# A transformer layer with a small conditional network: second norm's threshold by a Heron step, prepared marks, first norm's variance in two operations, side columns stored early, padded products and filler products

## The diff under test

- Second norm (`threshold`, `refine` in place of `newton2`, `h_norm`): ScalarE takes the root straight from the sums of squares, with scale and bias. With s that root and v the variance, the threshold is s/4 + v/(4s) minus the negated mean, four VectorE operations from the root on. The refined reciprocal root, which scales the output, is finished later, between the marks.
- Marks (`weigh_marks`): before the threshold exists, the larger of columns 1 and 2 is taken, and the smaller of that and column 0. One comparison with the threshold then gives the active rows. The masks are made after the running sum.
- First norm's variance (`u_var`, `u_var_sum`): one product over four tiles and one sum, in place of four products with a running sum each. The banks of PSUM are joined into one tensor for it.
- GpSimd prepares the two operator columns before it makes the output's scale and bias.
- Stores: columns 0 to 127 and 192 to 511 of groups 1 to 3 go out as soon as the tiles are scaled, columns 128 to 191 after their pass. Stores of groups 1 to 4: 3 * 4 + 1 in place of 4 + 3.
- Products with 64 or 32 contracted rows (`layer1`, the biases in `layer2`, `pick_w3`) now have 128, the added rows zero.
- Filler products on TensorE: `fill` in step s = 1 (2, 4 and 3 of 128 columns, fp32), `keep_busy` with 7 in place of 4.

```diff
-        bank = [ctx.enter_context(nc.psum_tensor(f"bank{n}", [P, 512], F32)) for n in range(8)]
+        u_ps = ctx.enter_context(nc.psum_tensor("u_ps", [P, 1024], F32))
+        bank = [u_ps[:, 0:512], u_ps[:, 512:1024]]
+        bank += [ctx.enter_context(nc.psum_tensor(f"bank{n}", [P, 512], F32)) for n in range(2, 8)]
...
-        b2_rows = sb("b2_rows", [KF, RW], F32R)
-        w3_rows = sb("w3_rows", [BLK, 3, RW])
+        b2_rows = sb("b2_rows", [P, RW], F32R)
+        w3_rows = sb("w3_rows", [P, 3, RW])
-        w_feat = sb("w_feat", [KF, 8, P], F32R)
+        w_feat = sb("w_feat", [P, 8, P], F32R)
-        featT = sb("featT", [KF, SLOTS], F32R)
+        featT = sb("featT", [P, SLOTS], F32R)
...
+            for g in range(1, G):
+                sp.wait_ge(o_scaled, g)
+                store(g, slice(0, OUT_LO))
+                store(g, slice(RES_END, D))
             sp.wait_ge(o_done, 1)
-            store(1, slice(0, D))
             sp.dma_start(out[:, 0, :], o_sb[0:BATCH, TPG, :]).then_inc(o_stored, 16)
-            store(2, slice(0, D))
-            sp.wait_ge(o_done, 2)
-            store(3, slice(0, D))
+            store(1, slice(OUT_LO, RES_END))
+            store(2, slice(OUT_LO, RES_END))
             sp.wait_ge(o_scaled, G)
             sp.wait_ge(last_scaled, 1)
             store(G, slice(0, OUT_LO))
             store(G, slice(RES_END, D))
+            sp.wait_ge(o_done, 2)
+            store(3, slice(OUT_LO, RES_END))
             sp.wait_ge(o_done, MAIN)
             store(G, slice(OUT_LO, RES_END))
...
             def sqrt2(g):
-                act.wait_ge(ve2_ready, g)
-                a.activation(sd2[:, 0:tiles(g)], ve2[:, 0:tiles(g)], ACT.Sqrt).then_inc(sd2_ready, 1)
+                act.wait_ge(h_squared, h_index(g, tiles(g) - 1) + 1)
+                after(act, thr_ready, g - 1)
+                a.activation(sd2[:, 0:tiles(g)], h_sq[:, own(g)], ACT.Sqrt, bias=eps_col[:, 0:1], scale=1.0 / D ** 3).then_inc(sd2_ready, 1)
...
+            for tile in (w_feat, b2_rows, featT):
+                ins = v.memset(tile[KF:P].bitcast(F32), 0.0)
+            ins.then_inc(pads_zeroed, 1)
...
-                for c in range(TPG):
-                    ins = v.scalar_tensor_tensor(q_prod[:, c, :], u_tile(c)[:, NS:NS + F], 1.0 / D, x_in[:, g - 1, c, :],
-                                                 ALU.mult, ALU.mult, accum_out=q_sum[:, c:c + 1])
-                ins.then_inc(var_summed, 1)
+                u_of_x = u_ps[:, :].rearrange("p (b n) -> p b n", b=2)[:, :, 0:2 * RG].rearrange("p b (k r) -> p b k r", k=2)
+                v.tensor_tensor(q_prod[:, :, :].rearrange("p (b k) f -> p b k f", b=2), u_of_x[:, :, :, NS:NS + F],
+                                x_in[:, g - 1, :, :].rearrange("p (b k) f -> p b k f", b=2), ALU.mult).then_inc(var_made, 1)
+
+            def u_var_sum(g):
+                dve.wait_ge(var_made, g)
+                v.reduce_sum(q_sum[:, :], q_prod[:, :, :], axis=AX.X).then_inc(var_summed, 1)
...
+            def threshold(g):
+                nt, T, mine = tiles(g), slice(0, tiles(g)), own(g)
+                dve.wait_ge(sd2_ready, g)
+                after(dve, scale_done, g - 1)
+                v.reciprocal(rs2[:, 0, T], sd2[:, T]).then_inc(root2[0], 1)
+                dve.wait_ge(root2[0], g)
+                dve.wait_ge(ve2_ready, g)
+                v.scalar_tensor_tensor(rs2[:, 1, T], ve2[:, T], HALF / 2, rs2[:, 0, T], ALU.mult, ALU.mult).then_inc(root2[1], 1)
+                dve.wait_ge(root2[1], g)
+                v.scalar_tensor_tensor(rs2[:, 2, T], sd2[:, T], HALF / 2, rs2[:, 1, T], ALU.mult, ALU.add).then_inc(root2[2], 1)
+                dve.wait_ge(root2[2], g)
+                dve.wait_ge(h_centre, g)
+                v.tensor_tensor(thr[:, T], rs2[:, 2, T], h_neg[:, mine], ALU.subtract).then_inc(thr_ready, 1)
+            def refine(g, k):
+                T = slice(0, tiles(g))
+                if k == 0:
+                    v.scalar_tensor_tensor(rs2[:, 3, T], rs2[:, 1, T], -1.0 / HALF, rs2[:, 0, T], ALU.mult, ALU.mult).then_inc(root2[3], 1)
+                else:
+                    dve.wait_ge(root2[3], g)
+                    v.scalar_tensor_tensor(rs2[:, 4, T], rs2[:, 3, T], 1.5, rs2[:, 0, T], ALU.add, ALU.mult).then_inc(root2[4], 1)
+            def weigh_marks(g):
+                nt, T, mine = tiles(g), slice(0, tiles(g)), own(g)
+                dve.wait_ge(h_added, h_index(g, nt - 1) + 1)
+                v.tensor_tensor(either[:, T, :], h1[:, mine, 1:2].to_broadcast([P, nt, 2]), h1[:, mine, 1:3], ALU.max).then_inc(either_done, 1)
+                dve.wait_ge(either_done, g)
+                v.tensor_tensor(pre[:, T, :], either[:, T, :], h1[:, mine, 0:1].to_broadcast([P, nt, 2]), ALU.min).then_inc(pre_done, 1)
...
-                v.tensor_tensor(marks[:, T, :], h1[:, mine, 0:3], thr[:, T].unsqueeze(2).to_broadcast([P, nt, 3]), ALU.is_gt
-                                ).then_inc(marks_done, 1)
-                for c in range(nt):
-                    ins = v.scalar_tensor_tensor(first_hit[:, c, :], h1[:, h_index(g, c), ALU_LO:ALU_LO + FIELDS * NIB],
-                                                 thr[:, c:c + 1], nib_w, ALU.is_gt, ALU.mult)
...
+                v.tensor_tensor(active[:, mine], pre[:, T, 1], thr[:, T], ALU.is_gt).then_inc(active_done, 1)
+                refine(g, 0)
                 dve.wait_ge(active_done, g)
                 run = slice(whole(pass_of(g)).start, mine.stop)
                 v.tensor_tensor_scan(active_sum[:, run], ones_row[:, 0:run.stop - run.start], active[:, run], 0.0, ALU.mult, ALU.add
                                      ).then_inc(sum_done, 1)
+                refine(g, 1)
+                v.tensor_tensor(masks[:, mine, 0], pre[:, T, 0], thr[:, T], ALU.is_gt).then_inc(add_marked, 1)
+                hits(0)
+                dve.wait_ge(add_marked, g)
+                v.tensor_tensor(masks[:, mine, 1], active[:, mine], masks[:, mine, 0].bitcast(F32), ALU.subtract).then_inc(masks_done, 1)
+                for c in range(1, nt):
+                    ins = hits(c)
+                ins.then_inc(hits_done, 1)
...
+            def fill(i, n):
+                pe_.wait_ge(h_added, i - 1)
+                for _ in range(n):
+                    t.matmul(ps_h[i % 2][:, 0:P], mean_ones[:, :], mean_ones[:, :], start=True, stop=True)
...
                 elif s == 1:
                     gather_group(1)
                     turn_selection(1, 1, 0)
+                    fill(h_index(e, 0), 2)
                     scan(e)
+                    fill(h_index(e, 0), 4)
                     hidden(e, 0)
                     for c in range(TPG):
                         embed(e + 1, c)
+                    fill(h_index(e, 1), 3)
                     count(g)
...
-                    keep_busy(4)
+                    keep_busy(7)
```

More of the change, by code:

```diff
@@ L36 @@
 HALF = 0.5
+ROW_CAP = 3e38
 OPC_ADD, ALU_LO, OP_START, NIB_A = 25, 16, 10, 0
@@ L78, in constants @@
     k[:, C_VAR:C_ROW] = wide.var(axis=1).reshape(8, P).T
-    k[:, C_ROW] = i < batch
+    k[:, C_ROW] = np.where(i < batch, ROW_CAP, -ROW_CAP)
     k[NFEAT - 1:PIPE_ROWS:NFEAT, C_ONE] = 1
@@ L138, in vit_layer @@
     PASSES = MAIN + len(more)
-    STORES = G + 3
+    STORES = 3 * G + 1
     which = list(range(1, MAIN + 1)) + [p for n, p, j in more]
@@ L164, in vit_layer @@
         var_pe = k_sb[:, C_VAR:C_ROW]
-        row_mask = k_sb[:, C_ROW:C_ONE]
+        row_cap = k_sb[:, C_ROW:C_ONE]
         ntri_bf = sb("ntri_bf", [P, P], BF16)
@@ L201, in vit_layer @@
         q_prod = sb("q_prod", [P, TPG, F])
+        eps_col = sb("eps_col", [P, 1])
         q_sum, ve1, sd1 = sb("q_sum", [P, TPG]), sb("ve1", [P, TPG]), sb("sd1", [P, TPG])
@@ L216, in vit_layer @@
         op_c, op_y = sb("op_c", [P, TPG + 1, 2]), sb("op_y", [P, TPG + 1, 2])
-        marks, both = sb("marks", [P, TPG + 1, 3]), sb("both", [P, TPG + 1, 2])
+        either, pre = sb("either", [P, TPG + 1, 2]), sb("pre", [P, TPG + 1, 2])
         masks = sb("masks", [P, ALL, 2], F32R)
@@ L269, in vit_layer @@
             sem(n) for n in ("h_ready", "h_added", "h_centre", "h_squared", "ve2_ready", "sd2_ready", "scale_done", "o_scaled"))
-        root2 = [sem(f"root2_{n}") for n in range(4)]
-        thr_step, thr_ready, marks_done, row_masked, both_done, masks_done, active_done, sum_done = (
-            sem(n) for n in ("thr_step", "thr_ready", "marks_done", "row_masked", "both_done", "masks_done", "active_done", "sum_done"))
+        root2 = [sem(f"root2_{n}") for n in range(5)]
+        thr_ready, either_done, pre_done, row_capped, add_marked, masks_done, active_done, sum_done = (
+            sem(n) for n in ("thr_ready", "either_done", "pre_done", "row_capped", "add_marked", "masks_done", "active_done", "sum_done"))
         hits_done, max_done, nib_done, op_step, op_done, op_hi, op_split, feat_done, rows_ready = (
@@ L445, in _ @@
             pool.wait_ge(wf_split, 1)
[L447 to L450, removed]
```

(50 more changed lines are left out.)

27 lines of the change are left out of this document (10 added, 17 removed).

## The computation

```
h = x @ W + position_table            # 16 x 1024 tokens, 29 features -> 512
h = concat(cls_tok, h)                # 1025 tokens
u = layernorm(h) @ B.T                # 128 states
s = decay_t * cumsum(u * min(1/decay_t, 1e6))     # along the tokens
h = h + s @ C.T
n = layernorm(h)                      # eps 1e-5
mark  = n[..., 0] > 0.5
m_add = mark & (n[..., 1] > 0.5)
m_sub = mark & ~(n[..., 1] > 0.5) & (n[..., 2] > 0.5)
# x_ge: per token, the first column > 0.5 in each of four fields of 16, and columns 105, 106 of n
y = where(m_add, net_a(x_ge), where(m_sub, net_s(x_ge), x_ge))   # three 160x160 layers, relu
out = n; out[..., 128:144] += 2*onehot(round(y0)); out[..., 144:160] += 2*onehot(round(y1))
out[..., 160] += carry                # each only where m_add or m_sub
h = h + out
```

## Where the time went without the edit

| | |
|---|---|
| median of 3 runs | 92.84 us (92.66 to 94.11) |
| the profiled execution: its own time | 91.7 us |
| its slowest core's span (core 1) | 89.8 us |
| spans of the eight cores | 86.1 to 89.8 us |
| granted TensorE clock, mean of each core | 0.916 (core 1) to 0.971 (core 2) |
| TensorE busy | 73.1 us (81%) |
| VectorE busy | 63.9 us (71%) |
| ScalarE busy | 39.9 us (44%) |
| GpSimd busy | 28.1 us (31%) |
| written to HBM | 4.20 MB |

### Its profile

The page is one execution under the profiler, slowest core; times in us unless marked ns, Lnnn a source line. Parts: engine busy times, 40 slices in busy tenths (PEclk is TensorE's granted clock), DMA queues, the critical chain, the costliest instruction groups (busy, mean ns, idle before and its releaser), DMA issues.

```text
span 89.8 us, 1407 instructions; the slowest of 8 cores (86.1 to 89.8 us)
## 1 busy us (share of the span) xinstructions
PE 73.1 (81%) x378; PEld 54.0 (60%) x378; DVE 63.9 (71%) x298; ACT 39.9 (44%) x91; POOL 28.1 (31%) x60
## 2 busy tenths in 40 slices
PE   5959959999999999797387999999988997994100
PEld 5859949998674895652364763755545774763000
DVE  0619997688678999999816999759995696925200
ACT  5120874100029462796045793877807860350000
POOL 5056000076007538569800528005280040000000
PEclk9999999999999999999755699999999858999955
DMA  1969999899999970001000000000008992019970
GB/s 31 160 112 246 376 360 237 124 154 274 234 279 367 216 168 5 1 0 4 0 7 0 0 4 0 0 0 4 0 0 276 289 303 78 0 51 362 313 221 6
DMA packets 10348, 11.82 MB, mean 132 GB/s; under 512 B 4638, under 2 KB 6430, under 8 KB 10336
## 3 DMA queue, kind: packets, MB, share of 16 engines
q1 hardware_dynamic: 10336, 11.69, 49.3%
HBM read 7.49 MB, written 4.20 MB: 130 GB/s over the span
## 4 chain that ended last, share of the span: by engine, by line
SPq 44%; PE 28%; issue 9%; DVE 9%; ACT 3%; DMA 3%; DVEq 1%
SPq L367 7%; PE bank L1159 6%; SPq L340 5%; SPq L366 5%; PE bank L1234 4%; SPq L380 4%; SPq L378 4%; SPq L337 3%; SPq L372 3%; PE bank L1211 3%; PE bank L1158 3%; DMA w_rows<-in_ffn 3%; SPq L331 3%; PE bank L1225 2%; PE bank L1186 2%
## 5 line engine op out<-in xcount | busy, mean ns | idle before, releaser
L1159 PE MATMUL bank<-wc_sb,stateT 128*128 128x512 f32 x32 | 17.2, 621 | 0.0
L512 ACT ACTIVATE o_sb<-h,h_sum 128x512 f32<-128x512 f32 x17 | 12.1, 715 | 2.0 <-DVE h L793 2.0
L520 ACT ACTIVATE o_sb<-h,out_bias,out_scale 128x512 f32<-128x512 f32 x15 | 11.0, 803 | 4.4 <-POOL out_bias L459 4.4
L793 DVE SCALAR_TENSOR_TENSOR h<-bank,pe_sb 128x512 f32<-128x512 f32 x16 | 10.9, 683 | 1.6 <-PE bank L1159 1.4
L1158 PE MATMUL bank<-w_x,xT 128*128 128x512 f32 x16 | 9.6, 597 | 1.3 <-DVE stateT L782 0.8
L475 POOL TENSOR_SCALAR sel<-k_sb,slot_of 128x128 fp32r<-128x128 f32 x13 | 7.8, 612 | 6.0 <-DVE slot_of L873 6.0
L1127 PE MATMUL bank<-BW,peT 128*128 128x160 f32 x64 | 9.6, 301 | 0.0
L1127 PEld LDWEIGHTS bank<-BW,peT 128*128 128x128 f32 x64 | 9.1, 193 | 0.5 <-issue 0.5
L431 POOL TENSOR_SCALAR xT<-xr 128x512 fp32r<-128x512 f32 x3 | 4.5, 1488 | 12.6 <-DMA xr<-in_x_rep 12.6
L1141 PE MATMUL bank<-pe_u,k_sb 128*128 128x160 f32 x32 | 7.3, 333 | 1.2 <-DVE r_x L678 0.9
L1141 PEld LDWEIGHTS bank<-pe_u,k_sb 128*128 128x128 f32 x32 | 5.4, 204 | 4.0 <-issue 2.7
(11 more groups left out here) (154 smaller groups left out, 157.6 us busy)
## 6 DMA issues: line engine op xcount, KB each, us to landing
out<-o_sb SPq DMA_DIRECT2D x3, 1024.0 KB
peT<-in_peT SPq DMA_DIRECT2D x4, 512.0 KB, 10.9
pe_sb<-in_pe SPq DMA_DIRECT2D x4, 512.0 KB, 15.8
out<-o_sb SPq DMA_DIRECT2D x1, 640.0 KB
xr<-in_x_rep SPq DMA_DIRECT2D x2, 256.0 KB, 9.1
wc_sb<-in_wc SPq DMA_DIRECT2D x1, 512.0 KB, 8.5
xr<-in_x_rep SPq DMA_DIRECT2D x1, 512.0 KB, 16.5
BW<-in_bw SPq DMA_DIRECT2D x1, 320.0 KB, 4.3
```

Source lines behind the costliest of these rows:

```text
L512: a.activation(o_sb[:, i, :], h1[:, i, :], ACT.Square, bias=h_sum[:, i:i + 1], scale=-float(D), accum_out=h_sq[:, i:i + 1]).then_inc(h_squ ...
L520: ins = a.activation(o_sb[:, i, :], h1[:, i, :], ACT.Identity, bias=out_bias[:, i:i + 1], scale=out_scale[:, i:i + 1])
L793: v.scalar_tensor_tensor(h1[:, i, :], ps_h[i % 2][:, :], 1.0, base, ALU.mult, ALU.add, accum_out=h_sum[:, i:i + 1]).then_inc(h_added, 1)
L1159: t.matmul(ps_h[i % 2][:, :], stateT[:, g % 2, c * P:(c + 1) * P], CT, start=False, stop=True).then_inc(h_ready, 1)
```

## Expected

Bound where the change acts by a chain alternating between VectorE and TensorE; threshold 0.4 + 0.5, clock 0.5 and end 0.6 sum to 2.0 us, so 92.84 becomes 90.8 us, range 89.2 to 92.8.

## Timing with the edit

The kernel now needs 3.3% less time.

| | before | after |
|---|---|---|
| median | 92.75 us (92.42 to 94.11, 4 runs) | 89.41 us (89.20 to 89.74, 4 runs) |
| ratio | | 0.9665, 95% interval 0.9604 to 0.9726 |
| the profiled execution's own time | 91.7 us | 89.74 us |
| its slowest core's span | 89.8 us | 87.9 us |
| spans of the eight cores | 86.1 to 89.8 us | 84.3 to 87.9 us |

The change made the kernel 3.3% faster. In some executions of these kernels cores of the chip got a lower clock and the time was some per cent longer; medians here are over all executions and ratios only over the undisturbed ones, so a ratio isn't exactly the quotient of the medians beside it, the profiles of the early stores alone and of the last experiment come from disturbed executions, and the last experiment, with three of four executions disturbed, has no ratio.

A forecast was written before the change was run, and what follows sets the result against it.

The forecast's parts named there:

- The end: After the last addition, 4.8 us of flag load and branch: early side stores take most traffic out, 0.6 us gained.
- the 3.38 us of "issue": Part of the 4.8 us of flag load and branch after the last addition, with nothing to wait for that shows.
- The threshold: Variance to running sum of active rows: sum some 1.1 us earlier, gaining 0.4 us for group 3, 0.5 for group 4.
- The clock: Low clock at 44 to 50 and 72 to 75 us: fuller arrays and fillers may shorten such stretches, 0.5 us net.
- The 2 us that the prediction allowed for nine fillers at the low clock: On TensorE where it is not idle: nine fillers at the half clock cost up to 2 us.
- The strongest way to the other side: Slowest core: fillers and seven busy products at half clock, low stretch in last pass, near 93.3 us; within 2% had 0.42.

The follow-up runs named there:

- the last experiment: The changed kernel with GpSimd's scale and bias first and without fillers: 88.93 us median of four executions, the fastest 87.51, against 91.29 for the kernel before.

## Looking back

### Why the prediction was right, and where its steps missed

The prediction was 90.8 us for a kernel of 92.84, in a range of 89.2 to 92.8; measured were 89.41 us against 92.75, ratio 0.9665 (0.9604 to 0.9726). Direction and range held, the range by 0.2 us. The sum was 2.0 us; measured were 3.3 us of time and 2.7 us in the mean of the eight cores' spans. Of its terms the 0.4 and 0.5 us of the shorter threshold held, the 0.5 us for fuller arrays and clock and the 0.6 us for the end were too small, and one loss, by the order on GpSimd, was not in it. That the total came within the range is in part luck, and about 1% of the 3.3% seems to be a kernel before that was slow in this measurement (in two later ones it took 91.60 and 91.29 us). The terms were 2.0 us too small together, and the loss that was left out took 1.25 us back.

**The main cause of the result** is that the output's side columns leave early, which takes 1.5 us off the end of the span, the largest of the gains (zero rows 1.0, threshold 0.9, clock in the last two passes 0.6). From the last addition of the network's result to VectorE's last instruction the mean of the eight cores was 5.21 us and is 3.85 us. Two runs show it from both sides: with the early stores alone, in the kernel before, the stage took a median of 3.63 us, and with the stores of the kernel before put back into the changed kernel 5.02 us in place of 3.74, and the time 90.59 us, 0.9929 (0.9883 to 0.9975) of the kernel before in the same series. It works at the end, where VectorE loads a flag and branches over the code for further passes. Before, the 16 DMA engines were full of stores until after 86 us on the slowest core, the packets with code came at 86.5 to 87.5 us, and the flag's load took 1.21 us; now the packets come at 84.8 to 85.8 us and the load takes 0.55 us. Taking the fillers out costs as much as putting the stores back (1.4 and 1.2 us of mean span), but without them the low clock costs 1.4 us in the last two passes, where it cost the kernel before 0.6; from before to after, the clock's share there is only that 0.6 us.

**The end.** The prediction put 0.6 us on it and said that the stores don't end the chain. That is so in name, since the chain ends on VectorE, but the term was mis-sized: the stage fell by 1.4 us and the rest of the span by 0.1 us. The step that failed is reading the flag's load and the 3.38 us of "issue" behind it, a time with nothing to wait for, as mostly a cost of their own. Over the eight cores the "issue" was 3.38 to 4.32 us with stores in flight and is 2.90 to 3.67 us without them, and the load fell from a mean of 1.17 to 0.55 us.

**The threshold.** The prediction took the running sum of the active rows to come 1.1 us earlier and 0.9 us of that to reach the end, 0.4 for group 3 and 0.5 for group 4. The sum came 1.5 us earlier in both, measured from the variance (3.5 to 2.0 us and 3.0 to 1.5 us). The stage from group 3 to group 4 fell by 0.47 us; adding zero rows to the products of the kernel before left that stage at 10.88 us, so those have no part in it. From group 4 to the second addition it fell by 0.9 us, of which the zero rows alone make 0.45, and 0.46 is left. This term held, by what is left over: no run put the old threshold back alone. In the stage from group 2 to group 3, where the first norm's variance in two operations acts too, 0.7 us more was to be had, and was had only when GpSimd's order was put back (10.51 us in place of 11.26, against 11.21 before).

**The clock.** 0.5 us net was taken for fuller arrays and fillers together. In the last two passes the low clock cost the kernel before about 0.6 us (means less stages at the full clock: 0.20 and 0.43 us) and the changed kernel near nothing, so this part of the term was close, but it hid what the fillers do. Without the nine products in the middle and three of the seven at the end, the changed kernel took 90.80 us, 0.9985 (0.9944 to 1.0026) of the kernel before in the same series, and a mean span of 87.56 us in place of 86.14. On one core TensorE then sat idle for 1.81 us ahead of the turn of group 3, where the kernel before on another core had no such wait; the clock fell on all eight cores between 44 and 56 us (three of eight in the changed kernel) and on six later (none in the changed kernel), at 1.9 us of stages. So the change made a longer idle time than the kernel before had and filled it in the same edit. That isn't all the fillers do: with GpSimd's order of the kernel before and no fillers, the clock still fell on four cores in the middle and on four later, the mean span was 1.0 us longer than with them, and the fastest of four executions 0.8 us above the median with them (87.51 against 86.71). Whether nine products in the middle or three at the end do more was not tried apart. The 2 us that the prediction allowed for nine fillers at the low clock was too little: four of them took 1.06 us on a core at the full clock and 1.92 us on one at the low clock.

**Zero rows** were taken as a matter of the clock. They are not: the bias product takes 0.34 us with 64 rows and with 128, and layer 2 gets shorter at the full clock. With the zero rows alone, in the kernel before, the second addition to the last took 3.82 us in place of 4.39, and the last two passes were 1.0 us shorter together. With 64 contracted rows the next weights were loaded 0.27 us after the product's start, with 128 rows 0.10 us after it, under the running product. The Trainium skill, page "TensorE: Matmul & The Clock Gate", section "The mechanism", says that weight loads overlap with products in flight only when the row group differs, and ahead of that it names the background weight buffer as a second way to load early; here they overlap with the same 128 rows, which the second allows and the first excludes, and not where 64 rows are followed by 128. Against the first the measurement decides. The same page, section "LDWEIGHTS (loading the stationary operand)", says that the load's own time doesn't hang on the number of rows; the trace agrees, 0.18 us for 64 rows and 0.19 us for 128.

**GpSimd's order** was not in the sum at all, though it stands in the change. The output's bias now comes behind the operator columns and behind the refined root, which is itself finished later; ScalarE starts to scale group 1 3.64 us after that group's variance in place of 2.21. With scale and bias made ahead of the operator columns' products again and all else kept, the scaling began 2.68 us behind the variance, the stages from group 1 to 2 and from group 2 to 3 fell by 1.5 and 0.75 us, and the kernel took 86.71 us against 91.60 for the kernel before in the same series, 0.9482 (0.9329 to 0.9635). The prediction looked only at who waits for the threshold, not at who waits for the scale.

**The strongest way to the other side** was that fillers and busy products run at the low clock and move it to the last pass. That didn't come: the clock in the last two passes was 1.00 until TensorE was done, on all eight cores, and the seven busy products ran at it.

**Terms hang together.** The zero rows alone brought the last additions forward by 1.0 us, and the stage behind them grew from 5.24 to 5.89 us: ratio 0.9941 (0.9866 to 1.0017). A term ahead of the end is worth its time only if the stores behind it move as well. The sum took the terms as independent.

### What to carry to other kernels

The branch that ends a program can need code that DMA has yet to bring, so send off what is ready long before it and leave only the last small pieces of the output for the end; look at the packets of instructions between the branch and the next instruction before you call that time fixed. When an edit reorders a side engine, list everyone who waits for each of its results: here 1 us of delay by GpSimd's order went through ScalarE's order into the next group, and was larger than what the edit saved there. Where small products alternate between row counts, try the same one for all of them, and check an idle stretch of TensorE for the clock that it costs later.

### What was not expected of the hardware

- A product on 64 contracted rows followed by one on 128 delays the load of the next weights: in layer 2 it is 1.28 us from one bias product to the next against 0.92 us with zero rows added (79.44 to 80.72 us before, 79.06 to 79.98 after).
- The load of one flag word into VectorE's registers took 1.21 us with stores in flight and 0.55 us without.
- The packets of code for the branch came 2.5 to 3.5 us after the last addition on the slowest core while the 16 DMA engines were full of stores, and 1.2 to 2.2 us after it in the changed kernel.
- The clock fell just behind 47 us on a core whose TensorE had been idle for 1.81 us ahead of that, and on another during an idle time of 0.94 us that followed one of 0.47 us.
